# Late expert blocks in nine slots of 128 rows and fifteen of 256, with new orders at the hand-over

**Trace summary.** One profiled execution on the slowest core, in us unless ns is written; L12 is line 12 of the kernel. 1 busy time (PEld: TensorE's weight loads), 2 busy tenths in 40 slices (PEclk: granted clock), 3 DMA queues, 4 the chain that ended last, 5 costly groups with the idle time before them and its releaser, 6 DMA issues.

```text
span 369.1 us, 8472 instructions
## 1 busy us (share of the span) xinstructions
PE 323.9 (88%) x2310; PEld 281.9 (76%) x2311; DVE 250.6 (68%) x816; ACT 247.2 (67%) x563; POOL 175.3 (47%) x212
## 2 busy tenths in 40 slices
PE   7878998998998979989788498899999999999920
PEld 7357694885957849679377498799999999999920
DVE  2568899999999898777975735585333434445962
ACT  5795987987879879696663366855655655655610
POOL 5000000714507145072360486387888887776870
PEclk9889999999999999999998699999999999999975
DMA  6693000100101001010012132124443233227744
GB/s 169 195 415 138 0 2 1 45 15 18 43 2 40 21 14 46 0 38 22 8 52 58 25 96 65 38 70 131 124 134 93 77 89 93 61 67 240 238 116 142
DMA packets 27574, 29.91 MB, mean 81 GB/s; under 512 B 4309, under 2 KB 22144, under 8 KB 27280
## 3 DMA queue, kind: packets, MB, share of 16 engines
q1 hardware_dynamic: 22992, 20.98, 19.0%
q0 software_dynamic: 4544, 8.47, 7.0%
HBM read 17.67 MB, written 12.68 MB: 82 GB/s over the span
## 4 chain that ended last, share of the span: by engine, by line
PE 56%; DVE 23%; issue 9%; ACT 4%; POOL 4%; DMA 2%; DVEq 1%; POOLq 0%; ACTq 0%; SPq 0%
PE ps L1334 15%; PE ps L1202 5%; PE ps L1320 5%; PE ps L1322 4%; PE ps L1321 4%; PE ps L1260 4%; POOL expert_out L470 3%; PE ps L1175 2%; DVE O L889 2%; PE ps L1236 2%; PE ps L1251 2%; DVE Ms L884 2%; DVE PT L854 2%; PE ps L1210 2%; DVE Cum L787 2%
## 5 line engine op out<-in xcount | busy, mean ns | idle before, releaser
L459 POOL DMA_INDIRECT expert_rows<-HR,SlotI x64 | 72.9, 1139 | 21.2 <-issue 20.6
L470 POOL DMA_INDIRECT expert_out<-YS,Ids x62 | 67.3, 1086 | 19.1 <-issue 17.7
L1334 PE MATMUL ps<-W,G 128*128 x624 | 75.9, 275 | 0.0
L447 POOL TENSOR_TENSOR PadP<-IdRw 128x1 f32<-128x1 f32 x47 | 12.7, 269 | 128.3 <-DVE HR L936 119.2
L1334 PEld LDWEIGHTS ps<-W,G 128*128 128x128 f32 x624 | 73.0, 192 | 0.0
L664 ACT ACTIVATE G<-ps 128x512 f32<-128x512 f32 x78 | 46.5, 598 | 9.9 <-PE ps L1322 4.5
L1320 PE MATMUL ps<-XThi,W1b 128*128 128x256 f32 x156 | 47.9, 307 | 5.8 <-DVE XTlo L1056 3.7
L1050 DVE CAST W1b<-W 128x1024 fp32r x39 | 27.2, 697 | 34.3 <-PE ps L1322 29.3
L1322 PE MATMUL ps<-XThi,W1b 128*128 128x256 f32 x156 | 44.5, 285 | 0.0
L1321 PE MATMUL ps<-XTlo,W1b 128*128 128x256 f32 x156 | 44.4, 285 | 0.0
L681 ACT ACTIVATE YS<-ps,Ids 128x128 f32<-128x128 f32 x62 | 19.4, 365 | 34.8 <-PE ps L1334 34.8
(11 more groups left out here) (195 smaller groups left out, 641.9 us busy)
## 6 DMA issues: line engine op xcount, KB each, us to landing
XR<-expert_rows SPq DMA_DIRECT2D x39, 130.0 KB
Y<-expert_out SPq DMA_DIRECT2D x8, 512.0 KB, 5.4
W<-in_w1T SPq DMA_DIRECT2D x1, 2048.0 KB, 10.2
W<-in_w2T SPq DMA_DIRECT2D x1, 2048.0 KB, 14.7
out<-X SPq DMA_DIRECT2D x8, 256.0 KB
expert_rows<-PadRow SPq DMA_DIRECT2D x9, 130.0 KB
Gate<-gate_rows SPq DMA_DIRECT2D x1, 1024.0 KB, 4.6
expert_rows<-HR,SlotI POOLq DMA_INDIRECT x64
```

The source lines that it names most:

```text
L459: nc.gpsimd.indirect_dma_start(rows_dram, bass.IndirectOffsetOnAxis(ap=SlotI[u][:, k, c:c + 1], axis=0), HR[u][:, k, c, :], None, bounds_c ...
L470: nc.gpsimd.indirect_dma_start(y_dram, bass.IndirectOffsetOnAxis(ap=Ids[to][:, half, 0:1], axis=0), YS[to][:, half, :], None, bounds_check ...
L1334: ins = mm(bank_y(j, r)[:, half * D:(half + 1) * D], G[r % 2][:, k, t], w2, start=(k == 0), stop=(k == KH - 1))
```

**Old kernel.**

- time, median of 3 runs: 371.35 us (369.83 to 372.0)
- profiled execution, its own time: 371.2 us
- its span: 369.1 us
- mean granted TensorE clock: 0.959 of full speed
- TensorE matmul busy: 323.9 us (88%)
- VectorE busy: 250.6 us (68%)
- ScalarE busy: 247.2 us (67%)
- GpSimd busy: 175.3 us (47%)

**Computes.**

```python
logits = jnp.einsum('bsd,ed->bse', x, router_w)        # x: 4096 tokens x 128, 8 experts
topk_vals, topk_idx = jax.lax.top_k(softmax(logits), 2)
...
for eid in range(e):
    w = jnp.sum(jnp.where(idx == eid, vals, 0), axis=-1)
    h = jax.nn.gelu(x_flat @ w1[eid].T, approximate=False)   # 128 -> 512
    y = h @ w2[eid].T                                        # 512 -> 128
    out = out + w[:, None] * y
...
return x + gb * out
```

**Modification.** Late slots now come in two sizes. The first nine (`HALVES`) hold 128 rows, one for each expert with an odd number of 128-row units and one to spare; the other fifteen hold 256. `parts(j)` is 1 for the small ones. A small slot has no high and low part: VectorE adds the two parts of the first layer's weights back into one fp32 matrix, and TensorE multiplies in fp32. The table of late slots is placed by 33 virtual experts in place of 24. The late loop is written out. SyncE loads all late slots ahead of the first fetch; batches 0 to 5 are fetched when slot 35 is scattered (was: block 30), batches 6 and 7 when all are (batch 6 was: block 34). VectorE combines after its last block. In the drain the words move, ScalarE converts the first two blocks' weights, and TensorE has eight warming matmuls.

```diff
+UNITS = (TOP * N + E * (P - 1)) // P - BH * EB
+HALVES = E + 1
+LATE = HALVES + (UNITS - HALVES) // BH
+NBLK = EB + LATE
-VE = CLASSES * E
+VE = E + 1 + CLASSES * E
-CLOSED = [(TOP * T * (B - 2 + k) + E * (BT - 1)) // BT for k in range(CLASSES - 1)]
+CLOSED = [EB + HALVES + (TOP * T * (B - 2) - EB * BT + E * (BT - 1)) // BT - HALVES // BH, NBLK]
+        def parts(j):
+            return 1 if EB <= j < EB + HALVES else BH
...
# all engines
-            with eng.Fori(0, TURNS) as i:
-                for r in range(TURN):
-                    step(i * TURN + (EB + r), r, i + EB // TURN, 2)
-            for j in range(EB + TURNS * TURN, NBLK):
+            for j in range(EB, NBLK):
                 step(j, j % TURN, j // TURN, NBLK - 1 - j)
...
# SyncE
-            rest = range(EB + loops * RING, NBLK)
-            next_load(rest[0], rest[0] % RING)
+            for j in range(EB, NBLK):
+                next_load(j, j % RING)
             results(CLOSED[0])
-            for b, j in enumerate(rest[1:]):
-                fetch(b)
-                next_load(j, j % RING)
-            for b in range(len(rest) - 1, B - 2):
+            for b in range(B - 2):
                 fetch(b)
             store(0)
             store(1)
-            results(CLOSED[1])
+            results(NBLK)
             fetch(B - 2)
-            for b in range(2, B - 3):
-                store(b)
-            results(NBLK)
             fetch(B - 1)
-            for b in range(B - 3, B):
+            for b in range(2, B):
                 store(b)
...
# GpSimd, c
-                for half in range(BH):
+                for half in range(parts(j)):
                     nc.gpsimd.indirect_dma_start(
...
# ScalarE, b and a
+                if parts(j) == 1:
+                    table(GELU)
+                    wait(act, "h_ps", j * HB + HB)
+                    wait(act, "y_ps", j - 1)
+                    nc.scalar.activation(G[r % 2][:, :, 0:P], bank_h(j, r)[0][:].rearrange("p (k t) -> p k t", k=KH),
+                                         ACT.Gelu).then_inc(s["gelu"], HB)
+                    return
...
+                if parts(j) == 1:
+                    wait(act, "xt_ps", j + 1)
+                    wait(act, "h_ps", j * HB - HB)
+                    nc.scalar.copy(XTf[r % 2], bank_x(j, r)[:, 0:P]).then_inc(s["xt_f"], 1)
+                    return
...
# ScalarE, drain
-                "be0:6 be1:6 sq0:7 sq1:7 sex:6 fill_a rm:7 fill_b 0 ot0:7 ot1:7 1 r2:7 2 3 h2t:7 be0:7 be1:7 "
-                "sex:7 4 5-15"), early,
+                "ek:7 rm:6 vg1:7 eq:7 sg0:7 ot0:6 ot1:6 kev:7 qb:7 sg1:7 vg2:7 sg2:7 sg3:7 r2:6 weights0 h2t:6 "
+                "vg3:7 weights1 be0:6 be1:6 sq0:7 sq1:7 fill_a sex:6 rm:7 fill_b 0 1 ot0:7 ot1:7 2 r2:7 3 4 "
+                "h2t:7 5 be0:7 be1:7 sex:7 6-15"), early,
...
# VectorE, a
+                if parts(j) == 1:
+                    hi, lo = (W1[:, bass.ds(at, 1), part, :].rearrange("p o n -> p (o n)").bitcast(F32) for part in range(2))
+                    v.tensor_tensor(W1f[r % 2], hi, lo, ALU.add).then_inc(s["w1_b"], 1)
+                    wait(dve, "xt_ps", j + 1)
+                    slot_free(dve, j, r)
+                    v.tensor_copy(Ids[slot_of(j, r)][:, 0:1, :], XR[r % RING][:, 0:1, D:RW].bitcast(U32)).then_inc(s["ids"], 1)
+                    return
...
# VectorE, drain and end
-                "gt1:7 ms:7 rd:6 rc:6 fill on:7 0 took 1 x2:7 st2:7 2 n2:7 3 ra:7 rs:7 4 rc:7 rd:7 5 table2 6 "
-                "table3 7 table4 8-15"), early,
+                "qe:7 qs:7 kt:7 table x2:6 st2:6 mk0:7 sta:7 mk1:7 n2:6 stb:7 wob:7 mk2:7 table1 mk3:7 gt0:7 "
+                "ra:6 rs:6 gt1:7 ms:7 fill rd:6 0 on:7 rc:6 1 took 2 x2:7 st2:7 3 n2:7 4 5 ra:7 rs:7 6 rc:7 rd:7 "
+                "7 table2 8 table3 9 table4 10-15"), early,
-            run_blocks(dve, step, then)
-            for b in range(5, B):
+            run_blocks(dve, step)
+            for b in range(B):
                 combine(b)
...
# TensorE, b
+                if parts(j) == 1:
+                    wait(pe, "gelu", (j - 1) * HB)
+                    for k in range(KH):
+                        ins = mm(bank_h(j, r)[0][:, k * P:(k + 1) * P], W1f[r % 2][:, k * P:(k + 1) * P],
+                                 XTf[r % 2], start=True, stop=True)
+                    ins.then_inc(s["h_ps"], HB)
+                    return
...
# TensorE, drain
+                    warm(8)
+                    a(0, 0, 0)
+                    a(1, 1, 0)
+                elif word == "first":
+                    b(0, 0, 0)
...
-                "sc3:7 lb0:6 S2:7 lb1:6 p2:7 S3:7 p3:7 ps:6 fill 0 to0:7 to1:7 1 pr:7 2 3 th2:7 lb0:7 lb1:7 4 "
-                "ps:7 5-15"), early,
+                "sc3:7 lb0:6 S2:7 lb1:6 p2:7 S3:7 p3:7 fill ps:6 first 0 1 to0:7 to1:7 2 pr:7 3 4 th2:7 5 lb0:7 "
+                "lb1:7 6 ps:7 7-15"), early,
```

More of the change, by code:

```diff
@@ L38 @@
 RING = 4
-NBLK = (TOP * N + E * (BT - 1)) // BT
 TURN = 8
@@ L42 @@
 EB = 16
-LATE = NBLK - EB
+UNITS = (TOP * N + E * (P - 1)) // P - BH * EB
+HALVES = E + 1
+LATE = HALVES + (UNITS - HALVES) // BH
+NBLK = EB + LATE
 assert EB % TURN == 0 and EB * BT <= TOP * T * EARLY - E * (BT - 1) + BT - 1
-TURNS = (LATE - 2) // TURN
 HELD = 5
 CLASSES = 3
-VE = CLASSES * E
+VE = E + 1 + CLASSES * E
 SNAPS = sorted({EARLY - 1, B - 3, B - 2, B - 1})
-CLOSED = [(TOP * T * (B - 2 + k) + E * (BT - 1)) // BT for k in range(CLASSES - 1)]
+CLOSED = [EB + HALVES + (TOP * T * (B - 2) - EB * BT + E * (BT - 1)) // BT - HALVES // BH, NBLK]
 WARM = (12, 0)
@@ L116, in build_program @@
         Jn = sa("Jn", [P, NBLK])
+        Qn = sa("Qn", [P, LATE])
         SC = sa("SC", [P, 4, B])
@@ L173, in build_program @@
         Cn = sa("Cn", [P, CLASSES, E])
-        CnI = sa("CnI", [P, 2, VE], I32)
+        CnI = sa("CnI", [P, 2, CLASSES * E], I32)
         Ve = sa("Ve", [P, 4, VE])
@@ L180, in build_program @@
         YS += [QB[:].rearrange("p h t -> p (h t)").rearrange("p (r h d) -> p r h d", h=BH, d=D)[:, r] for r in range(EB - TURN)]
+        W1f = [O[:, 2 * u:2 * u + 2, :].rearrange("p c v -> p (c v)") for u in range(2)]
+        XTf = [H2[:, u, :] for u in range(2)]
         a_ctx.close()
@@ L207, in slot_of, with wholes, scattered, slot_free @@
             return j if is_early(j) else r
-        def slot_free(eng, j, r, turn):
+        def parts(j):
+            return 1 if EB <= j < EB + HALVES else BH
+        def wholes(j):
+            return j - min(max(j - EB, 0), HALVES)
+        def scattered(r, j):
+            return 16 * sum(parts(i) for i in range(r, j, TURN) if not TURN <= i < EB)
+        def slot_free(eng, j, r):
             if not is_early(j):
-                wait(eng, f"ysc{r}", (turn - EB // TURN + 1) * (16 * BH))
+                wait(eng, f"ysc{r}", scattered(r, j))
         def bank_x(j, r):
@@ L229, in build_program @@
                  "w_lo steps table0 cnt_ps cnt_sb table tab_row tab_e pad_at padrow pads "
-                 "xt_ps xt_hi xt_lo w1_b h_ps gelu y_ps ys ids xblk0 xblk1 xblk2 xblk3 "
+                 "xt_ps xt_hi xt_lo xt_f w1_b h_ps gelu y_ps ys ids xblk0 xblk1 xblk2 xblk3 "
                  "ysc0 ysc1 ysc2 ysc3 ysc4 ysc5 ysc6 ysc7 ysc8 ysum ygb yfin out_dma ").split()
@@ L335, in first_row, with load @@
                 return sp.value_load(Tab[0:1, 0, j:j + 1] if isinstance(j, int) else Tab[0:1, 0, bass.ds(j, 1)], min_val=0, max_val=SPARE)
-            def load(at, r):
-                sp.dma_start(XR[r][:], rows_dram[bass.ds(at, BT), :].rearrange("(j p) d -> p j d", p=P)).then_inc(s[f"xblk{r}"], 16)
+            def load(at, r, n):
+                sp.dma_start(XR[r][:, 0:n, :], rows_dram[bass.ds(at, n * P), :].rearrange("(j p) d -> p j d", p=P)).then_inc(s[f"xblk{r}"], 16)
             def next_load(j, r):
@@ L343, in next_load @@
                 wait(sp, "ids", j + (1 - RING))
-                load(first_row(j), r)
+                load(first_row(j), r, parts(j))
             for u in range(2):
@@ L360, in _ @@
             sp.wait_ge(s["tab_row"], 2)
[L361 to L364, removed]
             def results(blocks):
                 for r in range(TURN):
-                    sp.wait_ge(s[f"ysc{r}"], 16 * BH * (1 + sum(j % TURN == r for j in range(EB, blocks))))
+                    sp.wait_ge(s[f"ysc{r}"], scattered(r, blocks))
                 sp.wait_ge(s[f"ysc{TURN}"], 16 * BH * (EB - TURN))
@@ L429, in _ @@
             nc.gpsimd.iota(Jn[:], pattern=[[1, NBLK]], base=0, channel_multiplier=0,
+                           allow_small_or_imprecise_dtypes=True).then_inc(s["const"], 1)
+            nc.gpsimd.iota(Qn[:, 0:HALVES], pattern=[[1, HALVES]], base=0, channel_multiplier=0,
+                           allow_small_or_imprecise_dtypes=True).then_inc(s["const"], 1)
+            nc.gpsimd.iota(Qn[:, HALVES:], pattern=[[BH, LATE - HALVES]], base=HALVES, channel_multiplier=0,
                            allow_small_or_imprecise_dtypes=True).then_inc(s["const"], 1)
@@ L674, in c @@
```

(116 more changed lines are left out.)

**After the run.** Change in run time: -3.5%.

| | before | after |
|---|---|---|
| time, median | 371.68 us (369.83 to 373.41, 4 runs) | 358.69 us (358.02 to 359.09, 4 runs) |
| ratio, 95% interval | | 0.9646 [0.9609, 0.9683] |
| span of the profiled execution | 369.1 us | 357.1 us |
| TensorE matmul busy | 323.9 us (88%) | 313.1 us (88%) |
| last matmul of the late blocks ends | 353.3 us | 338.8 us |

The kernel became 13 us faster (3.5%). Ratios and intervals are taken from executions in the fast state alone: one of the six executions of the kernel with its table in six pieces, beside the changed one (359.74 us, at a lower clock), is left out of its ratio, though its median has it.

A forecast was written before the change was run, and what follows sets the result against it. TensorE was taken to set the late pace without a gap, GpSimd a close second. The terms -10.3 + 1 - 3.5 + 4 summed to -8.8 us, so 362.5 us, with 80% between 357 and 368.

The forecast's parts named there:

- Late slots: Late stage: 15 blocks and nine halves replace 23 blocks, cutting TensorE's work from 78.9 to 68.6 us, minus 10.3.
- The new orders: Drain at the hand-over: first expert block's fill and later blocks go into waits like 221.95 to 226.86 us, minus 3.5.
- GpSimd: Late stage: GpSimd drops seven scatters and should just keep up, but starts two blocks later on batch 7, plus 1 us.
- The end: Tail: two fetches and six stores wait for the last scatter, all combines follow the last block's preparation, plus 4 us.

**Why the prediction came out right, and where its sum was off.**

The prediction was 362.5 us with 357 to 368; 358.69 us were measured, 13 us less than before where 8.8 were forecast. Two causes of like size made it. TensorE sets the pace of the late stage, as forecast, and the change takes seven of its 46 units of 128 rows away: 10.2 us in the trace, 6.0 in the kernel's time once the longer table that the small slots need is paid. And the new orders at the hand-over close a hole that the forecast did not name: 8.3 us in the kernel's time, where 3.5 were forecast. The two make 14.3 us; the later end and the written-out loop, which were not tried by themselves, are left with about +1.3, within the uncertainty of the two.

**Late slots: -10.3 us forecast, -10.2 in the trace.** The forecast took a small slot as two second-layer halves and a transpose, 1.9 us; it recurs every 1.90 us, a large one every 3.43 us as before, with no gap. With the late work put back into 23 blocks of 256 rows the kernel took 364.53 us, 6.0 us more by the ratios (of each kernel to the kernel before, measured together with it). That is less than 10.2, because the longer table goes away with the small slots.

The Trainium skill, in "FP8 and Floating Point Precision", section "TensorE Precision Notes", says that true fp32 takes four passes through the array. The trace agrees: four fp32 matmuls of 128 columns take 0.89 us and twelve fp32r ones (the reduced form of the three passes) of 256 columns 1.42 us, so a column costs 1.74 against 0.46 ns, 3.8 times. Plain fp32 is thus 25% dearer per row than the three fp32r passes; the small slot pays by computing fewer rows, not by its arithmetic.

**The new orders: -3.5 us forecast; the gain was elsewhere and larger.** The forecast took 3.5 of roughly 6 us that it counted as idle at a wait of 4.9 us at 221.95 us and just behind it, where the chain of waits leaves TensorE for a layernorm and a table load. That misread the chain: TensorE works on other blocks meanwhile and idles for only 1.29 of the 4.9 us, and for 3.07 us between 225 and 240 us in all, less than the gain that was taken there. The wait is untouched (217.09 to 222.00 us after, again 1.29 us idle); only one of 1.0 us behind it, for a layernorm's result, is gone.

What closed is a hole from 191 to 212 us, visible in the busy share of the page before and not followed up: VectorE's early table stood ahead of a layernorm (2.9 us), then TensorE waited 1.6 us for the router's counts and 3.7 us for the first block's operands behind VectorE's router work, and its clock fell twice. The second layer of the first block now ends 8.3 us earlier (207.53 in place of 215.82 us). TensorE's idle time from 190 us to there falls from 8.2 to 1.0 us, and 2.0 us of warming come in, so some 3 of the 8.3 us are an estimate of what the lowered clock had cost. With the old orders put back, and with them the conversion of two blocks' weights on VectorE and no warming, the kernel took 367.23 us, 8.3 us more by the ratios. Which of these parts does how much was tried for the warming alone: without it the first block ran at half the rate and the kernel took 360.93 us, 2.9 us more by the ratios, of which the traces show 0.6 to 1.0 us by the end of that block's second layer and leave the rest open.

**Left out: VectorE's longer table, +4.8 us in the trace.** The forecast had no term for the table of late slots, which grows from 24 to 33 virtual experts. It runs as a chain in which each operation waits for the one ahead: 25 small operations take 5.8 us where nine took 2.2, and the large ones are 0.97 us each on 792 elements where they were 0.72 on 552. A step is 3.43 us, so the next blocks' weights came late and TensorE waited 2.83, 1.09 and 0.88 us. With the same table cut into six pieces over six steps the kernel ran 3.0 us faster by the ratios than the changed one beside it (medians 355.55 against 358.00 us). In that pair's traces the waits for these operands fell from 3.1 to 0.7 us, the waits for late rows rose by 0.6, and a fall of the clock behind the longest wait was gone; the kernel with six pieces is 3.9 us ahead at the end of block 15 and 2.8 at its own end. The table's length thus costs some 4 us at its place and some 3 in the kernel's time.

The Trainium skill, in "VectorE: DVE Perf Modes", section "The TRN2 errata — SBUF-src ops pay a fixed extra latency per instruction", says that VectorE operations which read SBUF pay a fixed extra cost per instruction. The trace agrees: a table operation on one element took 0.15 us and one on 32 took 0.19.

**GpSimd: +1 us forecast, +0.2 measured.** It ends 5.9 us after the last matmul where it was 5.7. The forecast had it nearly full, at about 3.1 us a block. Before, it was catching up from batch 7's scatters: from 254 to 308 us it took 19 blocks with 0.6 us of waits for results in all, 2.85 us each, and then followed TensorE's 3.43.

**The end: +4 us forecast, +2.2 measured.** The term was put on what waits for the last scatter (two fetches and six stores in place of one and three) and on the combines, moved behind the last block. But the two fetches landed as fast as one had (3.90 against 3.95 us), the stores took 2.7 us behind the last combine as before, VectorE had finished the first six batches 1.5 us before the fetch landed, and only the second batch's three VectorE operations were added, 2.1 us.

So the failing step is the one on the hand-over: right in sign, read from the wrong wait, and without the new wait that the change brings. That the total came out near is luck in part. The second layer of the first block ends 8.3 us earlier than before and that of block 8 9.5; behind the table, at block 15 (the last early one), 4.8 are left, of which some 0.5 belong to the first small slot. So the two misses nearly cancelled, and the net of about -4.3 lies near the -3.5; the rest of the difference is the end, taken too dear.

**What to carry to other kernels.**

Where one engine runs without a gap, a smaller worst-case padding is worth its rows times that engine's cost per row, and here a sum from rows held to a few tenths. Every table of bookkeeping that such a change lengthens has to be laid against the slack of the step in which it runs: a chain of dependent small operations cost its count here (25 in 5.8 us, nine in 2.2), and can be cut over several steps. Time in which the chain of waits leaves an engine is not that engine's idle time (4.9 against 1.29 us). Before naming the wait that new orders will fill, list all of the bounding engine's idle windows and falls of its clock around the place, and take the largest.

**What was not expected of the hardware.**

With eight dummy matmuls of 2.0 us in a wait of TensorE the granted clock stayed at 2.4 GHz between 195 and 205 us in all five traces of kernels that have them; in the one trace of the new orders without them the first block's matmuls ran at 1.2 GHz behind waits of 0.44, 0.68 and 1.20 us. The kernel was 2.9 us slower by the ratios, of which the traces show 0.6 to 1.0 us up to the second layer of the first block. In one execution of the changed kernel the clock stayed full behind the 2.83 us wait at the table, and in another it was 0.66 of full over 245 to 250 us behind a wait of 2.45 us, so the same program's executions differ in it.
